# Attention and a top-2 expert layer: expert tiles given out in five tables instead of two, filler rows with ids of their own

### What is the reference?

```python
x = x + attention(layernorm(x), ctx_1024, ctx_1024)         # 16 heads of 8, causal, 128 positions
xf = layernorm(x).reshape(-1, 128)
logits = xf @ gate_w.T                                      # 8 experts
top_v, top_i = jax.lax.top_k(logits, 2)
probs = softmax(top_v)
combine = einsum('tk,tke->et', probs, one_hot(top_i, 8))
for wge, wue, wde, we in zip(wg, wu, wd, combine):          # 512 hidden
    acc += we[:, None] * ((silu(xf @ wge.T) * (xf @ wue.T)) @ wde.T)
x = x + acc
```

### What does the change do?

There are five tables (`NCH`). The first covers tiles 0 to 8 and uses the counts after four quads, the next three cover four tiles each after quads 5, 6 and 7, and the last covers tiles 21 to 38 after quad 8. All are made by one function, `table`, in nine parts; each of its operations waits for the one before. Tile loads of a table wait for the scatters of its quads only. Nine result stores instead of three have steps of their own among the scatters, and several routing steps of the last two quads lie one or more steps later. 2048 filler rows (eight tiles), each with an id of its own, and as many for padding, are set in SBUF in the place of `wdx`, stored to DRAM ahead of the load of `wdT`, and the padding at the region ends is copied from there within DRAM. Result stores no longer wait for the ones before them. `table` with its steps and what calls it is in the diff, cut to its core:

```diff
-QT = 5
-K1 = 4 * QT - 7
-K2 = NT - K1
+NCH = 5
+Q0 = NQ - NCH
+KC = (9, 4, 4, 4, NT - 21)
+KB = (0, 9, 13, 17, 21)
+SPARE = 8
 YR = XR
 SLOT = NU + 1
-LAST = SLOT + 18
-EARLY = 3
+LAST = SLOT + 25
+EARLY = 9
...
-    return 8 * q + 23 if q < NQ - 1 else SLOT + 11
+    if q == NQ - 2:
+        return SLOT + 7
+    return 8 * q + 23 if q < NQ - 1 else SLOT + 14
 
 
 def u_rank(q):
 
-    return 8 * q + 25 - q // (NQ - 2) if q < NQ - 1 else SLOT + 13
+    if q == NQ - 2:
+        return SLOT + 8
+    return 8 * q + 25 if q < NQ - 1 else SLOT + 16
 
 
 def u_place(q):
 
-    return 8 * q + 26 - q // (NQ - 2) if q < NQ - 1 else SLOT + 14
+    return u_rank(q) + 1
 
 
 def u_scatter(q, i):
 
+    if q == NQ - 3:
+        return SLOT + (2, 3, 5, 6)[i]
     if q == NQ - 2:
-        return SLOT + (9, 10, 12, 13)[i]
-    if q == NQ - 3:
-        return SLOT + (2, 3, 5, 5)[i]
-    return 8 * q + (27, 28, 30, 31)[i] if q < NQ - 1 else SLOT + 15 + i
+        return SLOT + (10, 11, 13, 15)[i]
+    return 8 * q + (27, 28, 30, 31)[i] if q < NQ - 1 else SLOT + (18, 20, 22, 24)[i]
 
 
 def u_result(j):
 
-    return SLOT + (7, 8, 14)[j]
+    return SLOT + (8, 9, 12, 16, 17, 19, 21, 23, 25)[j]
+
+
+def u_table(c, part):
+
+    first = u_place(Q0 + c) + 1
+    return first + part if c == 0 else first + 2 + part // 2
...
+        spare = wdx[:].rearrange("p e f -> p (e f)")[:, 0:4 * SPARE * RW].rearrange("p (n c) -> p n c", c=RW)
...
         def padding(queue, experts):
 
-            queue.wait_ge(s_tab, 1)
             for e in experts:
                 r = queue.value_load(padi[0:1, e:e + 1], min_val=0, max_val=DUMP - TW)
-                queue.dma_start(slots[bass.ds(r, TW), :].rearrange("(h p) c -> p h c", p=P), pad[:]).then_inc(s_padw, 16)
+                first = DUMP + (SPARE + e) * TW
+                queue.dma_start(slots[bass.ds(r, TW), :], slots[first:first + TW, :]).then_inc(s_padw, 16)
...
+            sp.wait_ge(s_padr, 1)
+            sp.dma_start(slots[DUMP:DUMP + 2 * SPARE * TW, :].rearrange("(n p) c -> p n c", p=P), spare).then_inc(s_dump, 16)
+            sp.wait_ge(s_dump, 16)
             sp.dma_start(wdx[:, 1:E + 1, :], a["wdT"].rearrange("p (e f) -> p e f", e=E)).then_inc(s_wd, 16)
 
-            sp.wait_ge(s_padr, 1)
-            sp.dma_start(slots[DUMP:DUMP + TW, :].rearrange("(h p) c -> p h c", p=P), pad[:]).then_inc(s_dump, 16)
-            def tile_in(j, index, ring, table):
-                r = sp.value_load(table[0:1, bass.ds(index, 1)], min_val=0, max_val=DUMP)
+            def tile_in(j, ring):
+                r = sp.value_load(srci[0:1, bass.ds(j, 1)], min_val=0, max_val=DUMP + (SPARE - 1) * TW)
                 sp.dma_start(xt[:, ring], slots[bass.ds(r, TW), :].rearrange("(h p) c -> p h c", p=P)).then_inc(s_xt[ring], 16)
 
-            sp.wait_ge(s_tab1, 1)
-            for i in range(4):
-                sp.wait_ge(s_scat[0][i], 32 * ((QT + 1) // 2))
-                sp.wait_ge(s_scat[1][i], 32 * (QT // 2))
-            for j in range(K1):
-                if j >= XR:
-                    sp.wait_ge(s_add[j % XR], 32 * (j // XR))
-                tile_in(j, j, j % XR, srci1)
-            padding(sp, range(E))
-            sp.wait_ge(s_padw, 16 * E)
-            sp.wait_ge(s_dump, 16)
-            for r in range(2):
+            def scattered(c):
+
                 for i in range(4):
-                    sp.wait_ge(s_scat[r][i], 32 * NQ // 2)
-            for j in range(K1, 2 * XR):
-                sp.wait_ge(s_add[j % XR], 32 * (j // XR))
-                tile_in(j, j - K1, j % XR, srci)
-            with sp.Fori(2, NT // XR) as h:
-                for r in range(XR):
-                    sp.wait_ge(s_add[r], h * 32)
-                    tile_in(h * XR + r, h * XR + (r - K1), r, srci)
-            for j in range(NT // XR * XR, NT):
-                sp.wait_ge(s_add[j % XR], 32 * (j // XR))
-                tile_in(j, j - K1, j % XR, srci)
+                    for r in range(2):
+                        sp.wait_ge(s_scat[r][i], 32 * ((Q0 + c - r) // 2 + 1))
+
+            for c in range(NCH):
+                sp.wait_ge(s_tab, c + 1)
+                if c == NCH - 1:
+                    padding(sp, range(E))
+                    sp.wait_ge(s_padw, 16 * E)
+                scattered(c)
+                for j in range(KB[c], KB[c] + KC[c]):
+                    if j >= XR:
+                        sp.wait_ge(s_add[j % XR], 32 * (j // XR))
+                    tile_in(j, j % XR)
...
-            pool.memset(pad[:], 0.0).then_inc(s_zero, 1)
+            pool.memset(spare, 0.0).then_inc(s_zero, 1)
             pool.wait_ge(s_c, 80)
             pool.tensor_copy(tokf[:], c_tok).then_inc(s_zero, 1)
             pool.wait_ge(s_zero, 2)
 
-            for h in range(2):
-                ins = pool.tensor_scalar(pad[:, h, P:P + 1].bitcast(I32), tokf[:, h:h + 1], 2.0 * T, None, ALU.add)
-            ins.then_inc(s_padr, 1)
-
+            pool.tensor_scalar(spare[:, :, P].bitcast(I32), c_pid, 0.0, None, ALU.add).then_inc(s_padr, 1)
...
-            def add(j, ring, par, earlier):
-
-                pool.wait_ge(s_yw, j + 1)
-                if not (isinstance(earlier, int) and earlier == 0):
-                    settle(pool, s_add[(ring - 1) % XR], earlier, s_spare_pool)
+            def add(j, ring):
+
+                settle(pool, s_yw, j + 1, s_spare_pool)
                 for h in range(2):
                     pool.indirect_dma_start(
                         out=ys[:, :],
                         out_offset=bass.IndirectOffsetOnAxis(ap=xt[:, ring, h, P:P + 1].bitcast(I32), axis=0),
-                        in_=yw[:, par, h, :], in_offset=None).then_inc(s_add[ring], 16)
+                        in_=yw[:, ring, h, :], in_offset=None).then_inc(s_add[ring], 16)
...
+                for c in range(1, NCH):
+                    if KB[c] == j + 1:
+                        pe.wait_ge(s_tab, c + 1)
+                e, e_last = tile(j, j % XR, 16 * ((j + 1) // XR + 1), e, e_last, j + 1 if j + 1 < 2 * XR else None, slot=j), e
+            pe.wait_ge(s_tab, NCH)
...
+                if q >= Q0:
+                    dve.tensor_copy(toti[:, q - Q0, :], rk[:, 4 * E:5 * E])
...
+            def table(c, part):
+
+                k, last = KC[c], c == NCH - 1
+                tiles = slice(KB[c], KB[c] + k)
+                g, w = (ge, gw) if last else (ge1[:, 0:k], gw1[:, 0:k])
+                counts = toti[:, c, :]
                 if part == 0:
-                    dve.wait_ge(s_rkc, NQ)
-                    dve.wait_ge(s_t1, links[0])
-                    link(dve.tensor_scalar(toti, rk[:, 4 * E:5 * E], float(TW - 1), None, ALU.add))
-                    link(dve.tensor_scalar(toti, toti, TW.bit_length() - 1, None, ALU.arith_shift_right))
-                    link(dve.tensor_copy(tiles, toti))
-                    link(dve.tensor_tensor(tiles, tiles, done[:, 0:E], ALU.subtract))
+                    if c == 0:
+                        link(dve.tensor_scalar(done, c_idx[:, 0:1].to_broadcast([P, E + 1]), 0.0, None, ALU.mult))
+                        link(dve.tensor_scalar(ebase, c_idx[:, 0:1], 0.0, None, ALU.mult))
+                    if last:
+                        link(dve.tensor_tensor(padi, counts, c_reg, ALU.add))
+                        link(dve.tensor_scalar(counts, counts, float(TW - 1), None, ALU.add))
+                    dve.wait_ge(s_pos, Q0 + c + 1)
+                    link(dve.tensor_scalar(counts, counts, TW.bit_length() - 1, None, ALU.arith_shift_right))
                 elif part == 1:
+                    link(dve.tensor_copy(full, counts))
+                    link(dve.tensor_tensor(avail, full, done[:, 0:E], ALU.subtract))
+                elif part == 2:
                     link(dve.tensor_tensor(tri, c_tri.rearrange("p (e f) -> p e f", e=E),
-                                           tiles.unsqueeze(1).to_broadcast([P, E, E]), ALU.mult))
+                                           avail.unsqueeze(1).to_broadcast([P, E, E]), ALU.mult))
                     link(dve.tensor_reduce(ends, tri, AX_X, ALU.add))
-                    link(dve.tensor_tensor(step, tiles, done[:, 0:E], ALU.add))
-                    link(dve.tensor_tensor(step, step, done[:, 1:E + 1], ALU.subtract))
+                elif part == 3:
+                    link(dve.tensor_tensor(step, full, done[:, 1:E + 1], ALU.subtract))
                     link(dve.tensor_scalar(step, step, -float(TW), float(REG), ALU.mult, ALU.add))
-                elif part == 2:
-                    link(dve.tensor_tensor(ge, c_idx[:, 0:K2].unsqueeze(2).to_broadcast([P, K2, E]),
-                                           ends.unsqueeze(1).to_broadcast([P, K2, E]), ALU.is_ge))
-                    link(dve.tensor_tensor(gw, ge, step.unsqueeze(1).to_broadcast([P, K2, E]), ALU.mult))
-                    link(dve.tensor_reduce(eidf, ge, AX_X, ALU.add))
-                    link(dve.tensor_reduce(srcf, gw, AX_X, ALU.add))
-                elif part == 3:
```

(193 more changed lines are left out.)

### Where does the old version spend its time?

The page is one execution under the profiler, slowest core; times in us unless marked ns, Lnnn a source line. Parts: engine busy times, 40 slices in busy tenths (PEclk is TensorE's granted clock), DMA queues, the critical chain, the costliest instruction groups (busy, mean ns, idle before and its releaser), DMA issues.

```text
span 514.0 us, 19008 instructions
## 1 busy us (share of the span) xinstructions
PE 387.7 (75%) x7098; PEld 304.7 (59%) x7099; DVE 352.5 (69%) x785; ACT 288.1 (56%) x660; POOL 263.1 (51%) x373
## 2 busy tenths in 40 slices
PE   0646768699999999998859499666989899999100
PEld 0312433367777777776637387555878788899100
DVE  4897667568889989988936547734666666666144
ACT  1223446567788677777536564534667667766100
POOL 2699990021425866867632877773434544444400
PEclk9967789699999999999988889978999999999855
DMA  9533314000000110101022121244212221210088
GB/s 260 171 102 102 91 47 181 2 3 6 3 5 4 36 35 26 37 30 31 25 55 59 37 57 38 64 121 118 62 53 55 59 62 55 63 45 32 31 253 237
DMA packets 38684, 35.39 MB, mean 69 GB/s; under 512 B 4209, under 2 KB 33777, under 8 KB 38481
## 3 DMA queue, kind: packets, MB, share of 16 engines
q1 hardware_dynamic: 31184, 19.08, 13.4%
q0 software_dynamic: 5696, 13.64, 7.9%
q10 hardware_dynamic: 1728, 1.60, 1.0%
HBM read 21.55 MB, written 12.75 MB: 67 GB/s over the span
## 4 chain that ended last, share of the span: by engine, by line
PE 32%; POOL 19%; issue 18%; DVE 13%; DMA 8%; ACT 5%; SPq 3%; ACTq 1%; DVEq 1%; POOLq 0%
POOL slots L544 11%; PE R L820 6%; PE R L806 4%; PE R L807 4%; PE R L808 4%; PE M L696 2%; DMA slots<-rows,posi 2%; DMA qc<-ys 2%; PE M L607 2%; DVE vz L1342 2%; DVE early L1108 2%; PE M L699 2%; DMA stackq<-in_stackq 2%; POOL x L488 2%; DVE rden L1161 2%
## 5 line engine op out<-in xcount | busy, mean ns | idle before, releaser
L554 POOL DMA_INDIRECT ys<-kc,early x78 | 78.7, 1009 | 84.8 <-DMA ys<-kc,early 45.7
L1154 DVE TENSOR_REDUCE negx<-R 128x8 bf16<-128x1024 f32 x64 | 78.0, 1218 | 18.2 <-PE R L674 17.6
L1347 DVE TENSOR_TENSOR pr<-vz,pr 128x512 f16<-128x512 f32 x78 | 54.0, 692 | 47.5 <-ACT pr L1009 47.3
L1009 ACT ACTIVATE pr<-vz 128x512 f16<-128x512 f32 x78 | 49.1, 630 | 51.8 <-DVE vz L1342 50.2
L544 POOL DMA_INDIRECT slots<-rows,posi x64 | 64.8, 1012 | 24.2 <-issue 17.2
L988 ACT ACTIVATE pr<-R 128x1024 f32<-128x1024 f32 x64 | 65.6, 1025 | 18.0 <-PE R L684 15.5
L1342 DVE SCALAR_TENSOR_TENSOR vz<-R,qc 128x512 f32<-128x512 f32 x78 | 53.7, 688 | 20.0 <-ACT qc L1004 11.2
L820 PE MATMUL R<-wdx,pr 128*128 x936 | 60.9, 223 | 5.3 <-DVE pr L1347 4.3
L696 PE MATMUL M<-pr,vz 128*32 128x128 f32 x1024 | 54.4, 283 | 9.9 <-DVE oT L1167 9.4
L820 PEld LDWEIGHTS R<-wdx,pr 128*128 128x128 f16 x936 | 57.0, 101 | 7.6 <-issue 6.2
L699 PE MATMUL M<-pr,oz 128*32 128x128 f32 x1024 | 53.0, 277 | 0.0
(11 more groups left out here) (206 smaller groups left out, 983.5 us busy)
## 6 DMA issues: line engine op xcount, KB each, us to landing
early<-slots SPq DMA_DIRECT2D x39, 132.0 KB, 2.3
qc<-ys SPq DMA_DIRECT2D x16, 256.0 KB, 4.8
x<-in_x SPq DMA_DIRECT2D x4, 512.0 KB, 8.4
ctxT<-in_ctxT SPq DMA_DIRECT2D x8, 256.0 KB, 3.3
rows<-in_wgT POOLq DMA_DIRECT2D x4, 512.0 KB, 4.4
rows<-in_wuT POOLq DMA_DIRECT2D x4, 512.0 KB, 4.1
wdx<-in_wdT SPq DMA_DIRECT2D x1, 2048.0 KB, 8.2
out<-x SPq DMA_DIRECT2D x8, 256.0 KB, 4.5
```

Source lines behind the costliest of these rows:

```text
L554: pool.indirect_dma_start(out=ys[:, :], out_offset=bass.IndirectOffsetOnAxis(ap=xt[:, ring, h, P:P + 1].bitcast(I32), axis=0), in_=yw[:, p ...
L1154: dve.tensor_reduce(negx[:, half, 64 * half:64 * half + 64].rearrange("p (i w) -> p i w", i=2)[:, :, 0:HG], R[:, 2 * (u % 3):2 * (u % 3) + ...
L1347: dve.tensor_tensor(hidl[:, 2 * par + hf], hid[:, 2 * par + hf], hidh[:, 2 * par + hf], ALU.subtract).then_inc(s_hl, 1)
```

### How fast was the old version?

| what | before |
|---|---|
| median of 3 runs | 514.16 us |
| the profiled execution: its time, and its span | 516.19 us, 514.0 us |
| mean granted TensorE clock | 0.914 |
| TensorE, VectorE, ScalarE, GpSimd busy | 387.7, 352.5, 288.1, 263.1 us |
| first and last load of a tile issued | 265.6 and 452.8 us |
| starts of three successive down products on TensorE in the steady stretch | 386.09, 390.57, 395.00 us |
| stores of results (`ys`): 78, mean of one on GpSimd | 1009 ns |
| stores of rows (`slots`): 64, mean of one on GpSimd | 1012 ns |
| load of `wdT` (2048 KB): issued, time to landing | 75.9 us, 8.2 us |
| ScalarE's first work in the attention loop (L979) | 98.6 us |
| small operations of the first table on VectorE | 0.16 to 0.2 us each |

### What did the forecast say?

The expert stage was taken to set the end. Gains of together minus 22.6 us, against plus 4, plus 0 to 2 and plus 1, gave net near minus 17: 497 us predicted, range 490 to 505.

### Faster or slower?

The kernel now needs 3.9% less time.

The kernel after takes 494.03 us (median of 4 runs, 493.3 to 495.58) against 513.83 us for the kernel before on the same chip (513.25 to 514.54): a ratio of 0.9609, with a 95% interval of 0.958 to 0.9637. It is 19.8 us faster. The profiled execution, one run of each kernel, has a span of 492.8 us (before 514.0, so 21.2 us less) and a mean granted TensorE clock of 0.924 (before 0.914).

A forecast was written before the change was run, and what follows sets the result against it.

The forecast's parts named there:

- The two load waits: Expert stage: with result stores between scatters and the last table needed at tile 21, TensorE's slot-load waits go, minus 10.
- Tile 0 earlier: Start of expert stage: the first nine tiles depend on the fourth quad only, so tile 0 starts at once, minus 5.
- the count: TensorE's wait for GpSimd's count: it still follows eight scatters, but its rank comes half a tile later, minus 2.
- The end: After the last tile: result stores no longer wait for each other and could start near 481.8 us, minus 3.6.
- The clock: TensorE: without idle stretches the granted clock drops less, minus 2.
- the tables cost 4 us, in attention only: VectorE during attention: tables 0 and 1 built link by link, about 23 more small operations plus gaps, plus 4.
- GpSimd nearly full: GpSimd in the first nine tiles: some 34 transfers at 1.3 us must fit, so it is full, plus 1.
- The filler store: Ahead of the wdT load: 2.1 MB of filler rows go first, plus 0 to 2.

### Why was the prediction right, and where it was not?

The forecast was 497 us with a range of 490 to 505; 494.03 us were measured, against 513.83 us for the old kernel. The direction and the main mechanism held. Two terms were badly off, and they are off in opposite ways: the gain at GpSimd's count was too small, and the table work among the tiles had no price at all. That the sum came within 3 us of the measured time owes something to this.

Tiles are timed below by one operation each, the subtraction on VectorE that makes a tile's low half. Each time is from a single trace; kernels that had run the same program up to there had tile 0 at 265.09 to 267.78 us.

**The main cause.** The new kernel is faster because TensorE no longer stops for slot loads among the first 14 tiles: these stops fell from 15.5 us, at tiles 0, 11 and 13, to none. Three things are needed for it. Results are stored between the scatters, so that ring slots come free in time; tiles 13 to 20 no longer depend on the last table, the padding and the last scatters; and tile 0 no longer waits for the fifth quad's scatters. With only three stores among the scatters instead of nine the new kernel took 507.75 us and waited 14.7 us for one load; with tile 13 waiting for the last table again it took 511.48 us and waited 18.4 us for one; with both it took 525.92 us. The old kernel on that chip took 515.56 us, and the unchanged new kernel would, by its ratio of 0.9609, take 495.4 us. With tile 0 made to wait for the fifth quad's scatters the kernel took 499.01 us, 5 us longer.

**The two load waits, minus 10 forecast.** In the trace they fall from 10.2 us to none, and the lead over the old kernel grows by 8.4 us between tiles 5 and 14: the term was right in size. Its picture of the cause, one load held by late result stores and the other by the second table, the padding and all scatters, was not quite: in the old kernel the table was ready at 330.3 us, but the padding went out only at 340.84 us, behind the load of tile 12, which waited for late result stores too. Undoing the changes in the new kernel costs 13 and 17 us, more than the old kernel paid. The held load comes at nearly the same time as in the old kernel (tile 13's goes out at 351.39 us, in the old kernel at 352.20), while TensorE is there sooner (tile 12 at 332.93 us and not at 346.74), so it waits longer. These figures are prices in the new schedule, not shares of the 19.8 us.

**Tile 0 earlier, minus 5 forecast, and the count, minus 2.** The wait for the load ahead of tile 0 (5.3 us) is gone, as forecast. Attention ends 1.2 us later, by ScalarE's last copy of the maxima, and tile 0 comes 3.2 us sooner. TensorE's wait for GpSimd's count of the seventh quad fell from 6.4 to 1.1 us, by 5.3 us where 2 were forecast; the count's last step starts at 291.8 and not at 296.0 us. The lead at tile 5 is 6.9 us and looks like the sum of the two terms, but the waits that went add to 10.6 us, and the difference was given back.

**The end, minus 3.6 forecast.** The first store of the last tile gained exactly that on the tile itself. With every store from tile 14 on waiting for the one before, the kernel took 500.07 us, 4 us more, and the tiles did not come later beyond the scatter. A store then paid 2.0 us of idle time on GpSimd for the landing of the one before. The Trainium skill, "DMA: Bandwidth & Descriptors", section "Anatomy of one DMA — SWDGE (gpsimd) path", gives such a transfer a fixed cost of about 2.0 us, mostly the wait until the write is confirmed; the 2.00 and 2.01 us of this trace are near it, counted from the end of GpSimd's own 0.96 us.

**The clock, minus 2 forecast.** The mean granted clock rose from 0.914 to 0.924 of the upper level (2.4 GHz), and from 270 to 340 us from 0.91 to 0.98. In the old kernel it was 0.66 from 290 to 300 us, at the wait for the count, and 0.79 to 0.87 in the three stretches of 10 us from 330 to 360 us, at the two load waits; in the new one it is 1.00 in each of these, but 0.83 from 300 to 310 us. What a lower clock costs is seen where tile 13 waits again: after the stop of 18.4 us the granted clock was 0.50, and the next tile followed after 7.3 us and not 4.4. The share of the clock in the 19.8 us was not measured alone.

**The step that failed: the tables cost 4 us, in attention only.** The forecast took 23 more small operations for the tables made during attention, plus 4, and put those among the tiles at nothing, without a reason. In all there are 60 more (845 instructions, not 785), with 10.4 us more busy time: 16 of them before tile 0 and 44 behind it. The loop of attention grew by 2.3 us, less than the 4. What the others cost is seen from a run in which 50 operations of the tables were done twice: it took 505.41 us, 11.6 us more, and in its trace some 6.6 us of that arose among the tiles, although VectorE is busy there for only 51.62 of 70 us. At 0.22 us each (6.6 us for 30 operations) the 44 behind tile 0 would cost some 10 us; this is an estimate from that run, and part of it can fall where the old kernel stood still anyway. It is part of the reason why the first fourteen tiles still take 5.7 us each ((345.98 - 265.80) / 14) and not 4.4; other routing work lies there too, and no run takes it out. The Trainium skill, "VectorE: DVE Perf Modes", section "The TRN2 errata", says that operations on SBUF pay a fixed extra per instruction whatever their size; the trace agrees, with means of 0.15 to 0.27 us for the tables' operations on only 8 elements and 0.30 to 0.31 us for those on 144.

**GpSimd nearly full, plus 1 forecast.** It was not the limit: it stood idle for 3.86 us before the last quad's scatters, waiting for VectorE's positions. **The filler store, plus 0 to 2 forecast:** nothing is seen of it; the load behind it landed near 93.4 us, 4 us before it was needed.

What stays open: in the traces, the waits that went add to 20.8 us among the tiles and 3.6 us at the end, 24.4 in all, while the lead at the last tile's store is 19.8 us. So some 4.6 us were given back; how much of it is due to the tables, how much to the later routing steps and how much to the scatter between two traces no run separates.

### What carries over to other kernels?

Where tiles are fed by work that is still being routed, write down for each tile the last event its load needs (table, scatters, padding, a free ring slot), and move each of them away from it. Where several hold successive tiles, shortening one alone may bring little: here either of two put back cost most of the gain (13 and 17 of 19.8 us). What putting one back costs is not its share of the gain, since the faster the rest has become, the longer it waits there. Small operations set between the steps of a pipelined loop are to be priced at their full length even on an engine that is idle for a quarter of the time, until a run with them doubled says otherwise.

### What did the runs show that had not been expected?

- Fifty linked operations of about 0.2 us on VectorE cost 11.6 us, nearly their whole length, among the tiles, where VectorE was busy for 74% of the time (51.62 of 70 us), as well as in attention, where it was busy for 93% (46.26 of 50 us).
- Eight copies of 132 KB within DRAM held the next load back by 12.4 us (issued from 339.00, load at 351.39 us); the old kernel's eight stores from SBUF, of the same size, by 11.4 us (340.84 to 352.20 us). Most of it is their issue on one queue, 9.8 and 9.1 us.
- With two dependences put back the costs of 13 and 17 us added to 31 us: a table made in steps between the tiles comes late itself (354.6 and not 338.1 us) when a tile before it waits.
- A store of 2112 KB from SBUF in rows of 528 bytes took 10.4 us, and a load of 2048 KB took 8.4 us.
